# Attention slots with the products of values and probabilities moved ahead of the scores, a longer lead for plain wide projections, and spread side work

**Trace summary.** One profiled execution on the slowest core, in us unless ns is written; L12 is line 12 of the kernel. 1 busy time (PEld: TensorE's weight loads), 2 busy tenths in 40 slices (PEclk: granted clock), 3 DMA queues, 4 the chain that ended last, 5 costly groups with the idle time before them and its releaser, 6 DMA issues.

```text
span 840.2 us, 21925 instructions
## 1 busy us (share of the span) xinstructions
PE 770.5 (92%) x9000; PEld 634.5 (76%) x9000; DVE 495.5 (59%) x874; ACT 428.3 (51%) x828; POOL 341.7 (41%) x565
## 2 busy tenths in 40 slices
PE   4987898899999999999999999999999998888885
PEld 3876677687877887887887877877887877766764
DVE  4589586655656665665544445344434456888771
ACT  2365456556445444547456435444455455555653
POOL 4245523779778777867320200110102213342321
PEclk9899899999999999999999999999999999999999
DMA  8500000000000020000020000000000000000000
GB/s 322 224 4 2 2 2 2 1 2 2 2 2 2 3 102 2 2 2 2 2 101 1 2 2 2 1 2 2 2 1 2 1 2 2 2 2 2 2 14 13
DMA packets 5665, 17.57 MB, mean 21 GB/s; under 512 B 1472, under 2 KB 3776, under 8 KB 4800
## 3 DMA queue, kind: packets, MB, share of 16 engines
q1 hardware_dynamic: 5568, 16.18, 5.3%
HBM read 15.65 MB, written 0.52 MB: 19 GB/s over the span
## 4 chain that ended last, share of the span: by engine, by line
PE 57%; DVE 26%; POOL 6%; issue 6%; ACT 5%; DMA 0%; ACTq 0%; SPq 0%; POOLq 0%; DVEq 0%
DVE top L812 12%; PE ps L1153 8%; PE ps L1096 7%; PE ps L1132 6%; PE ps L1097 6%; DVE shifted L821 5%; DVE o L833 5%; PE ps L955 4%; PE ps L1009 4%; PE ps L1032 3%; PE ps L973 3%; PE ps L964 3%; PE ps L1045 3%; PE ps L1116 2%; PE ps L999 2%
## 5 line engine op out<-in xcount | busy, mean ns | idle before, releaser
L629 ACT ACTIVATE probsT<-ps 128x512 f32<-128x512 f32 x256 | 139.7, 595 | 214.5 <-PE ps L1009 214.3
L812 DVE TENSOR_REDUCE top<-ps 128x8 f32<-128x1024 f32 x128 | 155.8, 1217 | 139.7 <-PE ps L973 77.6
L821 DVE TENSOR_TENSOR shifted<-ps,top 128x1024 f32<-128x1024 f32 x128 | 156.0, 1218 | 2.2
L1009 PE MATMUL ps<-small_sb,shifted 128*128 128x128 f32 x1024 | 145.5, 287 | 0.0
L514 POOL TENSOR_TENSOR var_eps<-mean_var,epsilon 128x2 f32<-128x2 f32 x48 | 9.4, 195 | 297.8 <-DVE mean_var L771 296.7
L1009 PEld LDWEIGHTS ps<-small_sb,shifted 128*128 128x128 f32 x1024 | 114.5, 145 | 18.2 <-issue 13.8
L569 POOL TENSOR_TENSOR qk<-unrotated,small_sb 128x512 f32<-128x512 f32 x64 | 80.5, 1278 | 47.4 <-ACT unrotated L702 47.4
L886 DVE TENSOR_TENSOR xs<-ps,xs 128x256 f32<-128x256 f32 x48 | 20.3, 423 | 113.1 <-PE ps L1153 95.6
L584 POOL TENSOR_SCALAR unrotated<-k,small_sb,zero 128x256 f32<-128x256 f32 x64 | 34.6, 555 | 122.4 <-ACT k L719 122.4
L1096 PE MATMUL ps<-hT,wide_w 128*128 128x256 f32 x256 | 80.1, 394 | 4.2 <-DVE o L833 1.2
L575 POOL TENSOR_TENSOR qk<-by_cos,qk 128x512 f32<-128x512 f32 x64 | 79.9, 1270 | 0.0
(11 more groups left out here) (108 smaller groups left out, 1279.2 us busy)
## 6 DMA issues: line engine op xcount, KB each, us to landing
wide_w<-weights_dram SPq DMA_DIRECT2D x4, 2048.0 KB, 8.0
w_sb<-weights_dram SPq DMA_DIRECT2D x3, 512.0 KB, 11.8
wide_w<-mod_w_dram SPq DMA_DIRECT2D x1, 1408.0 KB, 10.7
small_sb<-small_dram SPq DMA_DIRECT2D x1, 1233.5 KB, 7.7
w_sb<-weights_dram SPq DMA_DIRECT2D x4, 256.0 KB, 11.1
w_sb<-weights_dram SPq DMA_DIRECT2D x1, 768.0 KB, 13.2
xs<-x_dram SPq DMA_DIRECT2D x4, 128.0 KB, 3.4
out_dram<-xs SPq DMA_DIRECT2D x4, 128.0 KB, 1.8
```

Of the source, the lines that this page charges most:

```text
L629: nc.scalar.activation(probsT[k % 2][:, 4 * half:4 * half + 4, :], ring(("turned", n, half)).rearrange("p (j n) -> p j n", n=P), ACT.Exp, ...
L812: nc.vector.tensor_reduce(top[k % 2][:].rearrange("p (h b) -> p h b", b=NB), score_blocks(), AX.X, ALU.max).then_inc(top_ready, 1)
L821: nc.vector.tensor_tensor(shifted[k % 2][:].rearrange("p (h b) m -> p h b m", b=NB), score_blocks(), top[k % 2][:].rearrange("p (h b) -> p ...
L1009: last = nc.tensor.transpose(dst[:, j * P:(j + 1) * P], shifted[k % 2][:, 4 * half + j, :], ident)
```

**Timings so far.**

| what | before |
|---|---|
| median of 3 runs (lowest, highest) | 840.43 us (835.09, 845.48) |
| profiled execution: its own time, its span | 841.96 us, 840.2 us |
| mean granted TensorE clock | 0.986 of full speed |
| busy, share of span: TensorE, DVE, ACT, POOL | 92%, 59%, 51%, 41% |
| TensorE busy from 50 to 245 us (layer 0, start of layer 1) | 175.3 of 195 us |
| TensorE busy from 245 to 440 us (layer 1) | 192.1 of 195 us |
| TensorE busy from 440 to 635 us (layer 2) | 189.2 of 195 us |
| TensorE busy from 635 to 835 us (end of layer 2, layer 3) | 173.9 of 200 us |

**Computes.**

```python
# layer 0 (16 heads of 8); layers 1 and 2 have 16 heads of 64, layer 3 has 16 heads of 8
mod = silu(time_emb) @ Wmod + bmod
sh1, sc1, sh2, sc2, sh3, sc3 = jnp.split(mod, 6, axis=-1)
h = _ln(x, ln1_w, ln1_b) * (1 + sc1[:, None, :]) + sh1[:, None, :]
q, k, v = jnp.split(h @ Wqkv + bqkv, 3, axis=-1)
x = x + _attn(q, k, v) @ Wos + bos
h = _ln(x, ln2_w, ln2_b) * (1 + sc2[:, None, :]) + sh2[:, None, :]
x = x + _attn(h @ Wq + bq, context @ Wk + bk, context @ Wv + bv) @ Woc + boc
h = _ln(x, ln3_w, ln3_b) * (1 + sc3[:, None, :]) + sh3[:, None, :]
x = x + gelu(h @ W1 + b1) @ W2 + b2
# layer 1: q and k are rotated (rope: pairs times cos and sin), the context is normalized (_ln)
# layer 2: no rope; the MLP is gated: a * gelu(gate) @ W2
# layer 3: like layer 0, with ctx = text_embed @ W_ctx + b_ctx
```

**Modification.** In each slot TensorE now applies the probabilities of quad n-2 before it computes the scores of quad n, and DVE divides the products of quad n-2 before it takes the maximum of quad n. Plain wide quads (no rope) are projected two slots ahead and not one. The modulation projections, one small part at the start and the rest in slot 3, are cut in four parts (start, slots 1, 5 and 9). The normalization of the context moves from slots 16 to 19 to slots 13, 17, 21 and 27, with its statistics up to four slots and its scaling one slot ahead. The masking of keys counts each of its four passes, and the scores of quad q wait only for pass q.

```diff
 def lead(i):
-    return 1 if is_wide(i) and not is_rope(i) else 2
+    return 2
...
-CTX_NORM_AT = {16 + p: p for p in range(PAIRS)}
-MOD_SLOT = 3
-MOD_CUT = 1
+CTX_STATS_AT = {9: 0, 13: 1, 17: 2, 23: 3}
+CTX_SCALE_AT = {12: 0, 16: 1, 20: 2, 26: 3}
+CTX_NORM_AT = {13: 0, 17: 1, 21: 2, 27: 3}
+
+MOD_PARTS = [(0, 1), (1, 4), (4, 8), (8, SUBS)]
+MOD_AT = {1: 1, 5: 2, 9: 3}
...
@@ ring_places
-        if n == MOD_SLOT:
-            place(("mod", 1))
+        if n in MOD_AT:
+            place(("mod", MOD_AT[n]))
...
@@ GpSimd: mask_k
                 for v in range(QUADS):
-                    last = nc.gpsimd.tensor_scalar(k_masked[e % 2][:, v, :], k8[e % 2][:], small_part("head_mask")[:, v:v + 1],
-                                                   zero[:], ALU.mult, ALU.add)
-                last.then_inc(k_masked_ready, 1)
+                    nc.gpsimd.tensor_scalar(k_masked[e % 2][:, v, :], k8[e % 2][:], small_part("head_mask")[:, v:v + 1],
+                                            zero[:], ALU.mult, ALU.add).then_inc(k_masked_ready, 1)
...
-                if n + 1 in CTX_NORM_AT:
-                    normalize_ctx(CTX_NORM_AT[n + 1])
+                if n in CTX_SCALE_AT:
+                    normalize_ctx(CTX_SCALE_AT[n])
...
@@ VectorE
             for n in range(START, END):
                 if n == 0:
                     dve.wait_ge(rest_loaded, 16)
-                if n in QUAD:
-                    take_top(n)
                 if n - 2 in WIDE_NO:
                     divide(n - 2)
                 if n in QUAD:
+                    take_top(n)
                     shift(n)
...
-                if n == MOD_SLOT:
-                    make_mods(1)
-                if n + 2 in CTX_NORM_AT:
-                    take_ctx_stats(CTX_NORM_AT[n + 2])
+                if n in MOD_AT:
+                    make_mods(MOD_AT[n])
+                if n in CTX_STATS_AT:
+                    take_ctx_stats(CTX_STATS_AT[n])
...
@@ TensorE: scores
-                    pe.wait_ge(k_masked_ready, e + 1)
+                    pe.wait_ge(k_masked_ready, QUADS * e + q + 1)
...
@@ TensorE: the slots
             for n in range(START, END):
-                if n in QUAD:
-                    scores(n)
                 if n - 2 in WIDE_NO:
                     apply_probs(n - 2)
                 if n - 2 in NARROW_NO:
                     apply_probs8(n - 2)
+                if n in QUAD:
+                    scores(n)
                 if n - 1 in QUAD:
                     turn(n - 1)
                 for i in back8_at(n):
                     turn_back8(i)
-                if n == MOD_SLOT:
-                    project_mods(1)
+                if n in MOD_AT:
+                    project_mods(MOD_AT[n])
```

More of the change, by code:

```diff
@@ L462, in _ @@
         def _(sp):
-            cut, head = s_at[SMALL_CUT][0], 2 * MOD_CUT * P
+            cut, head = s_at[SMALL_CUT][0], 2 * MOD_PARTS[0][1] * P
             def load_x(p):
@@ L485, in _ @@
                 load_weights(s)
-            sp.wait_ge(mod_projected, 2)
+            sp.wait_ge(mod_projected, len(MOD_PARTS))
             load_weights(4)
@@ L686, in modulate @@
                 act.wait_ge(normT_ready, NORMT_NO[i] + 1)
-                act.wait_ge(mods_ready, 1 if s < MOD_CUT else 2)
+                act.wait_ge(mods_ready, 1 + [s in range(a, z) for a, z in MOD_PARTS].index(True))
                 for b in range(NB):
@@ L715, in take_qk8 @@
                 if e >= 2:
-                    act.wait_ge(k_masked_ready, e - 1)
+                    act.wait_ge(k_masked_ready, QUADS * (e - 1))
                     act.wait_ge(scores_ready, QUAD_NO[FIRST[NARROW_ITEMS[e - 2]] + QUADS - 1] + 1)
@@ L784, in make_mods @@
             def make_mods(j):
-                a, z = ((0, MOD_CUT), (MOD_CUT, SUBS))[j]
+                a, z = MOD_PARTS[j]
                 n = z - a
@@ L934, in project_mods @@
             def project_mods(j):
-                a, z = ((0, MOD_CUT), (MOD_CUT, SUBS))[j]
+                a, z = MOD_PARTS[j]
                 dst = await_place(("mod", j))
-                pe.wait_ge(mod_w_loaded[j], 16)
+                pe.wait_ge(mod_w_loaded[min(j, 1)], 16)
                 for n in range(2 * a, 2 * z):
```

**Effect.** Change in run time: -2.7%.

The changed kernel takes 817.93 us (median of 4 runs, 814.02 to 821.5), the kernel before, with one more run beside them, 842.13 us (median of 4 runs, 835.09 to 845.48): a ratio of 0.9731, 95% interval 0.9697 to 0.9764 (the two medians by themselves give 0.9713). It is 2.7% faster by the first ratio. The forecast was 834 us with a range from 822 us, so it is missed on the fast side. The profiled execution took 818.54 us, its span is 816.7 us and its mean granted clock 0.987 (0.986 before).

The account below looks back on a forecast made before the run. The prediction took the scores-maximum-subtraction loop to bound narrow slots and TensorE to bound wide slots. From 840.4 us it took 18 us saved and added 12 us lost in rope slots: about 834 us, range 822 to 847.

Parts of the forecast that it names:

- TensorE is nearly always busy in the wide slots and sets the pace: Wide slots (layers 1 and 2): TensorE, nearly always busy, was taken as the limit.
- "nothing" in the plain ones: Plain wide slots: longer lead frees scores from the copies, but the same banks hold back the products as long; no gain.
- a loss of 12 us in the rope ones: Rope slots: TensorE stands still about 0.9 us in some 13 of the 32 slots, 12 us lost.
- such a path through DVE for the narrow slots: Narrow slots: the loop scores, maximum, subtraction, scores sets the pace, 3.3 us with two DVE passes of about 1.2 us.
- the ring wait in rope slots: Rope slots without value projections: products wait about 0.9 us until the multiplication by cosine has read their two ring banks.
- no gain from the longer lead: Plain wide slots: projecting earlier frees the scores, but ring banks delay the products just as long; gain nothing.
- the narrow slots and the side work: Narrow slots, masking, context and modulation: 7, 3, 6 and 2 us saved, together 18 us.
- 7 for the order: Narrow slots: products ahead of scores hide most of the residual update, 24 items of about 0.4 us; 7 us saved.
- 11 were forecast: Side work: masking by quads saves 3 us, context waits and low clock after them 6 us, modulation matmuls 2 us.
- the 0.4 us that was forecast: Narrow slots behind an output projection: about 0.4 us for each of 24 items, from hiding the residual update.

**Why the prediction was wrong.**

**The main cause of the result.** The kernel went from 842.13 to 817.93 us, and two parts carry it. Side work spread over narrow slots and the finer masking, run alone, took the kernel to 827.97 us (ratio 0.9849). The new order of products, scores, division and maximum, run alone, took it to 825.2 us (0.9801). These are 12.3 and 15.1 us against the 840.28 us of the kernel before beside them; less the 3.4 us that the longer lead costs they make 24.0 us, and 24.2 us were measured. The second part holds what the forecast missed. In the wide slots of the kernel before, the division of the products stood behind the scores and the maximum, and the next query projection waited for the ring bank that the division read. The division is on the chain that ended last in 58 of the 64 wide slots before and in none after. With both orders changed the division is done before the transposes start. From the start of the transposes to the second pair of projections it takes 1.37 us where it took 1.74 in a plain slot without value or output projections. Sixteen plain slots without MLP work fell from 123.5 to 116.1 us with the orders alone, 0.46 us each.

**The step that failed: "TensorE is nearly always busy in the wide slots and sets the pace."** TensorE was busy in 192.1 of 195 us and 189.2 of 195 us there, and the table of TensorE's waits gave the division 1.7 us in all. From this the forecast had no gain for the wide slots, "nothing" in the plain ones and a loss of 12 us in the rope ones. But a wait that begins while matmuls drain leaves little idle time in the record. In those slots the transposes last 1.09 us on their own and let the next matmul start after 0.93 us. Where the projections waited they started after 1.15 to 1.24 us, and most of the delay was counted as busy: of the 6.0 us that sixteen plain slots without MLP work got shorter, 4.0 us were busy time before. The chain that ended last gave DVE 26% of the span, with the maximum at 12% and the division at 5%, and in nearly every wide slot it ran from scores through maximum and division to the projection. The forecast followed such a path through DVE for the narrow slots only, and had no term for the division. Wide slots with value or output projections, in which no new wait arose, got 0.31 to 0.36 us shorter each; at 0.35 us the 64 slots give 22 us, an estimate. Fourteen new waits of the products of 1.0 to 1.15 us (below) take some 15 us of it back, and the longer lead takes some more. The forecast had the wide slots lose 12 us, and from slot 32 to 96 they won 4.5 us (5.1 lost, 9.6 won): a difference of 16.5 us, about the whole miss from 834 to 817.93 us.

The Trainium skill, "TensorE: Matmul & The Clock Gate", Step-by-step: what each phase is for, says that the drain of one matmul overlaps the fill of the next in a stream, while a matmul by itself can't hide its drain. By that rule a wait costs the overlap as well as the gap that is seen; the traces agree, with starts 0.93 us apart without and 1.15 to 1.24 us apart with a wait behind transposes of 1.09 us.

**Both orders are needed.** With DVE's order alone the kernel took 840.16 us (ratio 0.9992), because the products themselves ended only when the maximum ended. With TensorE's order alone it took 911.13 us in one run, beside 839.14 us for the kernel before, because the division then stood behind scores that had moved back; the projections waited 1.14 us in a light plain slot.

**Right: the ring wait in rope slots.** The forecast had the products stand still about 0.9 us where their two banks had just been written by the query and key projections. The trace shows 1.01 us in such a slot, in 10 slots where the forecast had 13, and light rope slots went from 5.73 to 6.46 us. The forecast had no such wait outside the light rope slots, but in four slots, two rope and two plain, the products stand still another 1.14 to 1.15 us. They come right behind the first half of an MLP, and one of their two banks is that of its first projections, which ScalarE's gelu has to read first. In the timeline of one rope slot of the changed kernel:

```profile
342.28 1.28 ACT L670 ACT_TABLE_LOAD   x1
343.58 1.57 ACT L670 ACTIVATE hidden<-ps,small_sb 128x256 f32<-128x256 f32 x4
344.52 1.15 PE L988 MATMUL ps<-v,probsT 128*64 128x65 f32 x32 [1.14 <-issue]
```

The profile puts this wait down to no engine; that it is the bank is read from the kernel, and no run tests it. These slots take 10.0 us where they took 9.1 to 9.2 us. What else was missing is the gain beside the waits: slots with value or output projections went from 7.44 to 7.09 us and from 11.19 to 10.88 us. Sixteen rope slots lost 2.3 us net. With the old order put back in the rope slots of the changed kernel they took 120.8 us as before, and that kernel 813.26 us.

The Trainium skill, "Perfetto Trace Analysis", Optimization Strategy, reads the same gap repeated on the engine that should be full as a possible lack of SBUF or PSUM space for the next tile; the rope slots agree, with 10 such waits of up to 1.0 us put down to the cosine.

**Right: no gain from the longer lead.** The forecast had it give nothing, since the ring holds the products back for the same copies. In light plain slots the scores waited 0.33 us for the copies before, and the products wait 0.28 us for them now. The lead even costs a little: from slot 60 to 96 the changed kernel takes 286.1 us, and 282.7 us with the short lead.

**Right in sum: the narrow slots and the side work.** Forecast were 18 us. The start, the stretches from slot 0 to 32 and from 96 to 127, and the end together give 1.6 + 13.5 + 5.9 - 2.2 = 18.8 us. That the sum fits so well is partly luck. With the orders alone the stretches from slot 0 to 32 and from 96 to 127 gave 1.3 + 6.1 = 7.4 us, and the forecast had 7 for the order. The side work alone gave 1.7 us at the start and 10.8 + 3.0 us there, 15.5 us where 11 were forecast, at a clock of 1.00 from slot 0 to 32 against 0.94 before; how much of it the clock gave isn't known. The stretch from slot 0 to 32, 131.4 us in the changed kernel, took 133.6 and 134.1 us in the two kernels that differ from it only in rope slots or in the lead of plain ones, so some 2.5 us of it vary between executions. The first maximum comes 1.6 us sooner, as TensorE's waits for the masking fell from 5.2 to 1.6 us. The slots 16 to 19, which held the context work, took 22.7 us and take 14.2. The narrow slot behind an output projection fell from 4.49 to 4.03 us, the 0.4 us that was forecast. The end is 2.2 us longer; in its last 16 us the granted clock was 0.79 in the changed kernel, and 1.00 in the last 20 us of the kernel before. The changed kernel with the short lead has the same code there, ran at a mean clock of 1.000 and took 22.8 us for the end, so this loss isn't put down to the change.

**What to carry to other kernels.**

Read the chain that ended last for each stage before you call an engine the limit: an engine that is 97 to 99% busy can still wait once per slot for another one, and most of the wait hides in the overlap of its matmuls. Measure it by the distance between starts, with and without the wait. When work moves ahead in a loop, list both what it lets go sooner (here the division) and what it now waits for itself (here ring banks), slot kind by slot kind; the two can differ in sign between kinds, as they did between plain and rope slots.

**What the runs showed of the hardware.**

The granted TensorE clock falls in short stretches that differ between executions of the same program. Four executions of the changed kernel had mean clocks of 1.000, 0.994, 0.987 and 0.988 and took 814.02, 817.32, 818.54 and 821.5 us. The one at 0.987, which was profiled, had a clock of 0.79 in its last 16 us. From 32.5 to 38.5 us of the kernel before the granted clock was 0.50, that is 1.2 of 2.4 GHz. It fell at 32.0 us, in the middle of the block of modulation matmuls, which ran from 28.5 to 34.7 us with TensorE busy all the time. There the score matmuls of a narrow slot took 1.24 us against 0.73 us in the next slot at 1.00, in the timeline of the kernel before:

```profile
35.19 1.24 PE L955 MATMUL ps<-unrotated,q 32*128 32x128 f32 x16
...
39.97 0.73 PE L955 MATMUL ps<-unrotated,q 32*128 32x128 f32 x16
```

What decides where such a stretch falls wasn't tried.
